# Where the down products stand among the seven products of a unit, and who computes the last norm

## What was changed

Four parts. (1) A unit's two down products stand behind M1 and behind M6 (before: M3 and M6), in set 0 as two halves of one product, and in set 7 as well; set 6's products of tiles 4 to 7 are thereby added into R in set 7, and no longer gathered in PSUM with set 7's. VectorE adds the first one between D and C. (2) The row statistics of tiles 0 to 7 are spread over sets 4 to 6, two, four and two, instead of one in each unit of sets 5 and 6. (3) Their 1/sqrt, a chain of Newton steps on VectorE (`newton4`) at the end of sets 5 and 6, becomes Ln and Exp on ScalarE, in one block each behind units (5, 1, 1) and (6, 1, 1). (4) Of end tiles 0 to 5, VectorE does the statistics of 0, 2, 4 and ScalarE those of 1, 3, 5 (sum from VectorE's addition, then a Square with accumulation); GpSimd applies the norm, which ScalarE did.

```diff
-    TAIL = [4, 5, 0, 1, 2, 3, 6]
-    LASTB = (7, 4, 0, 1)
-    tpair = {4: 5, 5: 0, 0: 2, 1: 5, 2: 0, 3: 2, 6: 5}
+    TAIL = list(range(7))
+    tpair = [2, 5, 0, 2, 5, 0, 2]
+    LASTB = (5, 6, 7, 4)
+    ASTAT = (1, 3, 5)
+    DSTAT = (0, 2, 4)
+    STAT = {(4, 2): 0, (4, 3): 1, (5, 0): 2, (5, 1): 3, (5, 2): 4, (5, 3): 5, (6, 0): 6, (6, 1): 7}
     def fillers(k, q, m):
-        n = 4 * q // 2 + m
+        n = 2 * q + m
         if k == 0:
-            return [("b", 19, n)], []
-        if k == 7:
-            return [("u", 6, n)], []
-        return [("u", k - 1, 2 * n)], [("u", k - 1, 2 * n + 1)]
+            return ("b", 19, n, 0), ("b", 19, n, 1)
+        return ("u", k - 1, 2 * n), ("u", k - 1, 2 * n + 1)
...
 # TensorE, quad
             prod(bM1, wsum(m, q, 1), tsum(p, 1)).then_inc(*p_m(u + ("1",)))
+            down(behind1)
             take(bM3)
             prod(bM3, A(0, 0), tok(p, 0, 1)).then_inc(*p_m(u + ("3",)))
-            for f in behind3:
-                down(f)
...
             prod(bM6, A(1, 0), tsum(p, 2)).then_inc(*p_m(u + ("6",)))
-            for f in behind6:
-                down(f)
+            down(behind6)
...
+        def tail_tile(t):
+            b = tpair[t]
+            take(b, b + 1)
+            pe.wait_ge(*d_un[1].at(7))
+            hidden_ready(7)
+            for hc in range(4):
+                for hf in range(2):
+                    mm = e.matmul(bank(b + hf), gtile(7, hc, t),
+                                  WN[1][:, hc * 1024 + hf * 512:hc * 1024 + hf * 512 + 512],
+                                  start=(hc == 0), stop=(hc == 3))
...
 # VectorE, quad: D, then the first down addition, then C, S, F, the second one
+            down(behind1)
...
-            for f in behind3:
-                down(f)
...
 # VectorE, behind a unit
-            if k in (5, 6):
-                i = 4 * (k - 5) + n
+            if (k, n) in STAT:
+                i = STAT[k, n]
                 ve.wait_ge(*v_r.at(("u", 3, i)))
                 ln_stats(64 + i, rrow(i))
-                if n == 3:
-                    newton4(k - 5)
+                neg_mean(64 + i)
...
 # VectorE, end tiles
-            if t < 6:
+            if t in DSTAT:
...
 # ScalarE
         for k, q, m in PRODS:
             quad(k, q, m)
-            if k in (6, 7):
-                norm_out(4 * (k - 6) + 2 * q + m)
-        for t in TAIL[:6]:
-            norm_out(8 + t)
+            if (k, q, m) in ((5, 1, 1), (6, 1, 1)):
+                first = 64 + 4 * (k - 5)
+                for L in range(first, first + 4):
+                    ln_var(L)
+                for L in range(first, first + 4):
+                    exp_var(L)
+                for L in range(first, first + 4):
+                    shift(L)
+            if (k, q, m) in ((6, 0, 1), (7, 0, 1)):
+                for i in range(4 * (k - 6), 4 * (k - 5)):
+                    norm_out(i)
+        for t in range(6):
+            if t in ASTAT:
+                square_stats(t)
+            else:
+                ln_var(72 + t)
+                exp_var(72 + t)
+                shift(72 + t)
...
+        def square_stats(t):
+            L = 72 + t
+            ac.wait_ge(*v_r.at(("u", 7, t)))
+            ac.wait_ge(*a_y.at(t))
+            e.activation(lcol(L, NM), lcol(L, 0), AF.Identity,
+                         scale=-1.0 / 1024.0).then_inc(*a_sq((t, 0)))
...
+            e.activation(junk[:, :], rrow(8 + t), AF.Square, bias=lcol(L, NM),
+                         accum_out=lcol(L, 1)).then_inc(*a_sq((t, 1)))
...
 # GpSimd
+        for t in range(6):
+            L, r = 72 + t, rrow(8 + t)
+            gp.wait_ge(*v_r.at(("u", 7, t)))
+            gp.wait_ge(*a_sh.at(L))
+            e.tensor_scalar(r, r, lcol(L, RS), lcol(L, SH),
+                            ALU.mult, ALU.add).then_inc(*g_y(8 + t))
```

More of the change, by code:

```diff
@@ L318, in build_nc @@
     d_x2 = [dsig("x2t%d" % k, range(k, 16, 3)) for k in range(3)]
-    d_y = dsig("y", list(range(8)) + [8 + t for t in TAIL[:6]] + [(15, 0), (15, 1)])
+    d_y = dsig("y", list(range(14)) + [(15, 0), (15, 1)])
     d_y2, d_y3 = dsig("y2"), dsig("y3")
@@ L323, in build_nc @@
     q_turn = lambda i: (d_qt[i % 2] if i < 28 else d_qt[i - 26])
-    LTAIL = [72 + t for t in TAIL[:6]]
+    LTAIL = [72 + t for t in DSTAT]
     LNS = list(range(72)) + LTAIL + [78]
@@ L341, in build_nc @@
     v_o = sig("v_o", range(16))
-    v_nm = sig("v_nm", list(range(32, 48)) + LTAIL)
+    v_nm = sig("v_nm", list(range(32, 48)) + list(range(64, 72)) + LTAIL)
     v_h2 = sig("v_h2", range(4, 8))
     v_r = sig("v_r", [(n, t) for n in range(19) for t in range(4)] +
-              [f[1:] if f[0] == "b" else f for u in PRODS for fs in fillers(*u) for f in fs] +
+              [f[1:3] if f[0] == "b" else f for u in PRODS for f in fillers(*u)
+               if f[0] == "u" or f[3] == 1] +
               [("u", 7, t) for t in TAIL])
@@ L353, in build_nc @@
     v_t = sig("v_t", [(0, x) for x in (1, 2, 3, 12, 21)] + [(1, x) for x in (1, 3, 21, 2, 12)])
-    v_nb = sig("v_nb", [(b, x) for b in range(2) for x in range(13)])
     v_end = sig("v_end", [14, "y0", "y1"])
@@ L357, in build_nc @@
     v_lb = sig("v_lb", range(4))
-    a_ln, a_rs = sig("a_ln", list(range(48)) + LTAIL + [78]), \
-        sig("a_rs", list(range(48)) + LTAIL + [78])
+    LTALL = [72 + t for t in range(6)]
+    a_ln, a_rs = sig("a_ln", list(range(48)) + list(range(64, 72)) + LTALL + [78]), \
+        sig("a_rs", list(range(48)) + list(range(64, 72)) + LTALL + [78])
     a_ht = sig("a_ht", [(j, c) for j in range(9) for c in range(4)] +
@@ L367, in build_nc @@
     a_cw = sig("a_cw", (0, 2, 4, 6))
-    a_sh = sig("a_sh", list(range(32, 48)) + LTAIL)
+    a_sh = sig("a_sh", list(range(32, 48)) + list(range(64, 72)) + LTALL)
     a_xh = sig("a_xh", range(16))
@@ L378, in build_nc @@
     a_m = sig("a_m", [(k, q, x) for k in range(8) for q in range(2) for x in range(2)])
-    a_y = sig("a_y", list(range(8)) + [8 + t for t in TAIL[:6]])
+    a_y = sig("a_y", range(8))
+    a_sq = sig("a_sq", [(t, x) for t in ASTAT for x in range(2)])
     a_t = sig("a_t", ["nm", "sq", "lv", "rs", "sh", "y"])
@@ L383, in build_nc @@
     g_bo, g_b2, g_xd = sig("g_bo", range(16)), sig("g_b2", range(16)), sig("g_xd", range(16))
+    g_y = sig("g_y", range(8, 14))
     g_ws = sig("g_ws", PRODS)
@@ L642, in prod, with half_second @@
             return mm
+        def half_second(n, tile, part):
+            if part == 0:
+                take(0, 1)
+            pe.wait_ge(*w_in("wn0"))
+            for hc in range(4 * part, 4 * part + 4):
+                pe.wait_ge(*v_g.at((n - 16, hc)))
+                for hf in range(2):
+                    mm = e.matmul(bank(hf),
+                                  GB[n % 2][:, hc * 512 + tile * 128:hc * 512 + tile * 128 + 128],
+                                  S[3][:, hc * 1024 + hf * 512:hc * 1024 + hf * 512 + 512],
+                                  start=(hc == 0), stop=(hc == 7))
+            if part == 1:
+                mm.then_inc(*p_s((n, tile)))
+                free[0] = free[1] = v_r.at((n, tile))
         def down(f):
             if f[0] == "b":
-                second(f[1], f[2], 3, "wn0")
+                half_second(*f[1:])
                 return
@@ L663, in quad @@
             A = lambda i, j: wblk(k, m, q, i, j)
-            behind3, behind6 = fillers(k, q, m)
+            behind1, behind6 = fillers(k, q, m)
             pe.wait_ge(*g_w.at(u))
@@ L697, in hidden_ready @@
                 pe.wait_ge(*v_y.at(0))
-        def tail_half(k, t, b, first, last):
-            pe.wait_ge(*d_un[k % 2].at(k))
-            hidden_ready(k)
+        def tail_tile(t):
[3 more added lines that the diff above has]
+            hidden_ready(7)
             for hc in range(4):
                 for hf in range(2):
[L705 to L708, removed]
+                    mm = e.matmul(bank(b + hf), gtile(7, hc, t),
+                                  WN[1][:, hc * 1024 + hf * 512:hc * 1024 + hf * 512 + 512],
+                                  start=(hc == 0), stop=(hc == 3))
+            mm.then_inc(*p_s(("u", 7, t)))
+            free[b] = free[b + 1] = v_r.at(("u", 7, t))
         def last_tile():
@@ L712, in last_tile @@
                 take(b)
-                for j in range(8):
-                    u, hc = 6 + j // 4, j % 4
+                for hc in range(4):
                     w = hc * 1024 + k * 256
-                    mm = e.matmul(bank(b)[:, 0:256], gtile(u, hc, 7), WN[u % 2][:, w:w + 256],
-                                  start=(j == 0), stop=(j == 7))
+                    mm = e.matmul(bank(b)[:, 0:256], gtile(7, hc, 7), WN[1][:, w:w + 256],
+                                  start=(hc == 0), stop=(hc == 3))
                 mm.then_inc(*p_lt(k))
@@ L809, in tensor_program @@
             quad(*u)
[L811 to L814, removed]
         for t in TAIL:
[L816 to L823, removed]
+            tail_tile(t)
         last_tile()
@@ L989, in down @@
```

(54 more changed lines are left out.)

## What the kernel has to compute

```python
def _layernorm(x, eps=1e-5):                      # no gain, no bias
    return (x - mean(x)) / sqrt(var(x) + eps)

x = _layernorm(x + attention_block(x))            # includes its own FFN and a dense layer
wg, wu, wd = (w.astype(f32) / 127 for w in (w_gate, w_up, w_down))   # 3072 hidden, 1024 wide
gate, up = x @ wg.T, x @ wu.T
x = _layernorm(x + (silu(gate) * up) @ wd.T)
```

## Baseline

| what | before |
|---|---|
| time, median of 3 | 1422.55 us |
| profiled execution: its own time, its span | 1424.17 us, 1422.5 us (slowest core; the others 1410.9 to 1420.7) |
| TensorE busy, of the span | 1338.4 us (94%) |
| VectorE, ScalarE, GpSimd busy | 718.0, 415.4, 440.6 us |
| granted TensorE clock, mean | 0.987 |
| granted clock, stretch 1260 to 1310, 1310 to 1360, 1360 to 1388 us | 0.90, 0.92, 0.95 |
| granted clock, 1100 to 1260 us | 1.00 |
| TensorE waiting in 1095 to 1388 us for VectorE's down addition (L1005) | 27.1 us in 22 waits, longest 10.6 |
| the same for F (L1037) | 13.2 us in 3 waits, longest 10.8 |

### Profiler output for the unedited kernel

The page is one execution under the profiler, slowest core; times in us unless marked ns, Lnnn a source line. Parts: engine busy times, 40 slices in busy tenths (PEclk is TensorE's granted clock), DMA queues, the critical chain, the costliest instruction groups (busy, mean ns, idle before and its releaser), DMA issues.

```text
span 1422.5 us, 18180 instructions; the slowest of 8 cores (1410.9 to 1422.5 us)
## 1 busy us (share of the span) xinstructions
PE 1338.4 (94%) x6340; PEld 612.5 (43%) x6340; DVE 718.0 (50%) x1107; ACT 415.4 (29%) x714; POOL 440.6 (31%) x294
## 2 busy tenths in 40 slices
PE   5999999999999999999999999999999998996875
PEld 4444444454444444444444444444444343442323
DVE  5756864357611121112125565524256677678866
ACT  4722332205734212211213435211121121121234
POOL 0034331237190000000101212240047687774810
PEclk9999999999999999999999999999999999998988
DMA  8673541579739420220103347500202222023112
GB/s 203 164 156 82 109 100 38 83 180 244 90 72 184 82 59 0 60 59 0 60 16 82 90 110 157 171 0 1 89 0 89 90 89 77 18 84 118 59 60 119
DMA packets 123960, 126.08 MB, mean 89 GB/s; under 512 B 92896, under 2 KB 109536, under 8 KB 120928
## 3 DMA queue, kind: packets, MB, share of 16 engines
q1 hardware_dynamic: 120848, 91.05, 24.4%
q0 software_dynamic: 2736, 33.56, 12.5%
q10 hardware_dynamic: 288, 0.33, 0.1%
HBM read 121.24 MB, written 8.39 MB: 91 GB/s over the span
## 4 chain that ended last, share of the span: by engine, by line
PE 78%; DVE 11%; issue 6%; DMA 4%; ACT 1%; DVEq 0%; SPq 0%; ACTq 0%; POOLq 0%
PE PS L597 20%; PE PS L583 14%; PE PS L630 8%; PE PS L640 8%; PE PS L470 6%; PE PS L499 5%; PE PS L654 4%; PE PS L612 4%; PE PS L568 4%; PE PS L484 3%; DVE R L1005 3%; PE PS L512 2%; DMA S<-wff 2%; DMA xsA<-xkv 1%; DVE ED L1019 1%
## 5 line engine op out<-in xcount | busy, mean ns | idle before, releaser
L597 PE MATMUL PS<-S,GB 128*128 128x512 bf16 x1280 | 283.5, 381 | 2.2 <-DMA S<-wff 2.2
L1095 DVE TENSOR_TENSOR R<-R,PS 128x1024 f32<-128x1024 f32 x80 | 97.7, 1222 | 332.5 <-PE PS L597 332.5
L583 PE MATMUL PS<-T,S 128*128 128x512 bf16 x1024 | 225.1, 379 | 0.3 <-ACT GB L1364 0.3
L597 PEld LDWEIGHTS PS<-S,GB 128*128 128x128 bf16 x1280 | 125.6, 98 | 154.7 <-issue 4.8
L1364 ACT ACTIVATE GB<-PS,pv 128x512 bf16<-128x512 f32 x128 | 86.0, 685 | 246.2 <-PE PS L583 246.2
L583 PEld LDWEIGHTS PS<-T,S 128*128 128x128 bf16 x1024 | 100.1, 98 | 121.3 <-issue 0.8
L654 PE MATMUL PS<-WN,GB 128*128 128x512 bf16 x416 | 99.9, 383 | 28.6 <-DVE R L1005 28.6
L630 PE MATMUL PS<-T,S 128*128 128x512 bf16 x512 | 112.0, 379 | 0.0
L470 PE MATMUL PS<-S,HT 128*128 128x512 bf16 x448 | 102.9, 383 | 2.5 <-DVE HT L900 2.5
L1550 POOL TENSOR_TENSOR acc<-acc,Ering 128x1024 f32<-128x1024 f32 x31 | 66.2, 2134 | 112.7 <-ACT Ering L1307 110.5
L1576 POOL TENSOR_TENSOR GB<-GB,CC 128x1024 bf16<-128x1024 bf16 x16 | 34.2, 2141 | 190.0 <-DVE CC L1028 190.0
(11 more groups left out here) (168 smaller groups left out, 1779.7 us busy)
## 6 DMA issues: line engine op xcount, KB each, us to landing
S<-wff POOLq DMA_DIRECT2D x8, 2048.0 KB, 17.7
xsA<-xkv SPq DMA_DIRECT2D x16, 512.0 KB, 6.0
xsB<-xkv SPq DMA_DIRECT2D x16, 512.0 KB, 3.9
R<-xkv SPq DMA_DIRECT2D x16, 512.0 KB, 8.9
xsD<-xkv SPq DMA_DIRECT2D x16, 512.0 KB, 4.6
WG<-wgT SPq DMA_DIRECT2D x8, 1024.0 KB, 7.8
WU<-wuT SPq DMA_DIRECT2D x8, 1024.0 KB, 10.2
WN<-wdT SPq DMA_DIRECT2D x8, 1024.0 KB, 5.2
```

The costliest lines, as they stand in the source:

```text
L583: mm = e.matmul(bank(b), S[s_f1[q]][:, c * 1024 + hc * 128:c * 1024 + hc * 128 + 128], T[:, c * 2048 + t * 512:c * 2048 + t * 512 + 512], ...
L597: mm = e.matmul(P[pr][:, hf * 512:(hf + 1) * 512], GB[n % 2][:, hc * 512 + tile * 128:hc * 512 + tile * 128 + 128], S[ws][:, hc * 1024 + h ...
L1095: e.tensor_tensor(rrow(i), rrow(i), src, ALU.add).then_inc(*v_r((n, tile)))
```

## Timing with the edit

Faster: a run takes 3.6% less time than it did.

The changed kernel took 1373.83 us (median of 4 executions; the ratio rests on 1369.91, 1372.44 and 1375.22), the kernel before 1423.26 us. The ratio is 0.9638, 95% interval 0.9588 to 0.9689: faster, inside the stated range.

The account below looks back on a forecast made before the run. TensorE was taken to bound the units and VectorE the end. 1422.5 - 22 (units) - 26 (Newton chains) + 1.5 (set 7) - 7 (end) = 1369; with 2 for token sums and the tight fit, 1371 us, range 1362 to 1384.

Parts of the forecast that it names:

- units of sets 0 to 6, less token sums and the tight fit: Earlier first addition frees banks 0 and 1: 0.8 us from each of 28 units, 22 us, with 2 us set against it.
- two Newton chains with the lower clock behind them: Behind sets 5 and 6: TensorE's idle 10.6 and 10.85 us, plus some 2.5 us of clock each, all removed, 26 us.
- set 7, 44 matmuls a unit instead of 36: In set 7, the added matmuls take a unit from 9.2 to 9.6 us, 1.5 us lost.
- end: End tiles: three without statistics on VectorE give 5.7 us, a shorter TensorE queue about 1.5; 7 us in the sum.
- The next gate: In each unit, M2 behind F: F ends near 6.7 us, M2 comes up at 6.9, just fitting at 9.6 us a unit.
- The statistics in the units, and GpSimd: Statistics of 1.9 us a tile fit VectorE's 2 us slack; GpSimd's nearest operations, 2.1 to 2.4 us, stay off the path.

## Review

### Why the prediction was right

The time fell by 49 us, 3.6%, close to the forecast 1371 us, for the two reasons that it gave, and they are of nearly equal size: with the order of the down products and their additions put back alone the kernel took 1391.0 us and 22.4 us more between the first and the last unit; with the Newton chains put back on VectorE alone it took 1391 to 1394 us and 22.5 more there. The whole change had taken 46.3 us out of that stretch (345.2 to 298.9 us).

| term | forecast | read from the two traces |
|---|---|---|
| units of sets 0 to 6, less token sums and the tight fit | 22 - 2 = 20 us | 23.4 |
| two Newton chains with the lower clock behind them | 26 | 24.0 |
| set 7, 44 matmuls a unit instead of 36 | -1.5 | -1.1 |
| end | 7 | 5.3 |
| ahead of the stage | 0 | -2.9 |

The chains' 24.0 is the surplus of the four intervals of before that they stretched (20.24, 12.9, 20.24, 11.2 us) over 10.41, 10.41, 10.41 and 9.3; set 7's is three intervals at 9.61 against 9.3, 9.3 and 9.17; the units' 23.4 is what remains of 46.3. That the sum came within 3 us is in part luck: 3.4 us more than forecast in the units stand against 2.0 less from the chains, 1.7 less at the end and 2.9 lost ahead of the stage.

**The units: what frees the two banks.** In each unit of the eight sets TensorE does seven products, M1 to M7, and two down products into the same two PSUM banks; VectorE puts the seven together in four steps, D, C, S and F, and adds the down products into the rows. The prediction said that the second one waits for these banks, because VectorE adds the first one too late, and that an addition in time ends this. That is shown, and more sharply than it was put. With the product put back behind M3 but its addition ahead of S, the kernel took 1368.83 and 1373.34 us, no slower than the change; with both behind, the product behind M3 and the addition behind S, it took 1391.0. With the product left behind M1 and the addition put back behind S it took 1455 to 1458 us, slower than the kernel before. So the addition's place in VectorE's order makes the gain; the product had only to be done by then. This holds for sets 1 to 6, some 20.0 of the 23.4 us. The other 3.4 are set 0's, where M2 had waited for F 2.7 us in 4 waits: they stayed gained with the order put back, as there one product of 16 matmuls had become two halves of 8.

**The next gate.** It was said that M2, which waits for F, would just fit, at 9.6 us a unit. F ended 6.7 us behind M1's end, as forecast, but M2 came up then too and not at 6.9: the unit took 9.61 us in set 7, with about 0.1 us of wait left. With the product behind M3 and the addition ahead of S it took 9.50.

**The Newton chains.** A chain is the 1/sqrt of four tiles' norms, done on VectorE in thirteen small steps that wait for one another. It was said that each blocks VectorE, and that TensorE then idles some 10 us and runs on at a lower clock. With them back, TensorE waited 9.50 us and its next eight matmuls took 3.23 instead of 1.89 us. The slack that VectorE now has in a unit, some 2 us, did not hide them: the first chain held VectorE from 1267.2 to 1278.7 us, 11.5 us.

**The statistics in the units, and GpSimd.** Both were put off the path, and were: TensorE was busy for 40.00 of 40.00 us where the statistics now stand, and the chain of work that ended last, followed back from the last instruction, holds nothing of GpSimd's in the stage. What spreading the statistics gave was not tested alone. GpSimd's norm took 1.19 us a tile, where the prediction had only a bound of 2.1 to 2.4 from its two-input operations. The Trainium skill, GPSIMD Engine Reference, section "Engine selection", says that GpSimd is about half as fast as VectorE on two inputs but roughly at line rate on one. The trace agrees, with 1.19 us for this one-input operation and 2.14 for GpSimd's two-input sums on as many float32 elements, where VectorE's take 1.21 to 1.23 us.

**The step that was mis-sized** is the end. Of its 7 us, the three tiles without statistics on VectorE gave the 5.7 that were forecast (seven tiles in 14.41 us, before 20.12). The other 1.5, for a shorter TensorE queue ahead of the first end addition, came to 0.24 on the slowest core: TensorE idled 2.14 us while VectorE finished the last hidden columns, and then ran at the lower level, a granted clock of 0.50 or 1.2 GHz, so that the first addition came 3.29 us behind the first of eight matmuls. The same idle stood on all eight cores. On the four that kept 2.4 GHz the first addition came 2.06 us behind, and the queue gave 1.46 us, what was forecast: so the clock took the rest, and whether it falls there differs from core to core. The kernel before had idled 2.10 us at this place and kept 2.4 GHz on all eight. Behind the seven tiles, the end took 9.7 us instead of 9.1. ScalarE's statistics, whose cost the prediction put at nothing, now stand in the chain of work that ended last (1363.10 to 1368.25 us), and VectorE waits 0.41 us for them. The end's parts were read from the traces, and not tested by a run of their own.

**What was not foreseen** is 2.9 us lost ahead of the stage, where TensorE on the slowest core of the profiled execution waited 6.9 us for ScalarE in code that the change does not touch. No other core of that execution shows this wait, and the profiles of the four experiments reach the stage at 1029.7 to 1036.1 us without that wait, so nothing shows it to come from the change.

### What to carry to other kernels

When a matmul group waits for a bank, look at what the engine that empties the bank does first: moving one addition ahead in VectorE's order was worth 0.8 us in each unit of sets 1 to 7, and moving the matmuls was worth nothing. A chain of tiny dependent operations on an engine that also empties PSUM costs its whole length less the slack there, and then the matmul clock behind it; put it on an engine where nobody waits for it, as ScalarE here. Before moving an operation, work out the next gate (here M2 behind F, with a margin of about nothing): it sets how much of the wait can be had back.

### What the runs showed of the hardware

The clock can cost as much as the wait before it, and the length of the wait alone does not tell whether it will. With the addition put back behind S, TensorE waited 2.02 us in nearly every unit; behind most of those waits about eight matmuls ran at half clock and the unit took 13.36 us, behind others none did and it took 11.67. At the end of the changed kernel one idle of 2.14 us stood on all eight cores; the clock fell behind it on four and stayed on four. With the product and its addition both put back, and waits of about 0.8 us a unit, the units stayed at 10.41 us and the granted clock at 1.00 (1080 to 1355 us). The Trainium skill, TensorE: Matmul & The Clock Gate, section "A second HAM failure mode: psum-queue depth-cycling", describes such swings: short, frequent idle times between matmul groups that cycle through PSUM banks make the clock swing between its two levels. The run with 2.02 us waits agrees, with 0.64 granted in 1229.0 to 1233.5 us and 1.00 in 1242.4 to 1246.0 us; the run with waits of 0.8 us does not show it.
